# A fused attention and sparse feed-forward kernel: dummy products, a joined inverse, split block copies, another bank pair and a new order of work

**Profile.** How to read it: one execution, slowest core, us unless ns; L and a number is a source line. 1 busy time by engine, 2 the same in 40 slices (tenths; PEclk the granted TensorE clock), 3 DMA queues, 4 the chain that set the end, 5 groups by cost and what they waited for, 6 DMA issues and landing times.

```text
span 445.5 us, 5286 instructions
## 1 busy us (share of the span) xinstructions
PE 429.4 (96%) x1932; PEld 346.7 (78%) x1932; DVE 398.6 (89%) x491; ACT 247.7 (56%) x383; POOL 15.4 (3%) x20
## 2 busy tenths in 40 slices
PE   6989699999999999999999999999999999999987
PEld 2766488888788887888878887888878888788876
DVE  2499987999899898989899898998899898998996
ACT  2358454547735665639556467447646485454441
POOL 6000000000010000100001000100001000000010
PEclk9699989999999999999999999999999999999999
DMA  4950400110023100610014100411006000030013
GB/s 130 318 225 0 149 1 27 67 54 0 1 95 47 55 0 1 141 40 15 0 62 80 53 2 0 113 31 53 1 0 141 1 3 0 0 49 0 0 16 81
DMA packets 18009, 22.88 MB, mean 51 GB/s; under 512 B 5392, under 2 KB 11088, under 8 KB 17984
## 3 DMA queue, kind: packets, MB, share of 16 engines
q1 hardware_dynamic: 15104, 17.44, 11.7%
q0 software_dynamic: 2176, 4.26, 6.2%
q10 hardware_dynamic: 704, 0.85, 0.7%
HBM read 14.23 MB, written 8.32 MB: 51 GB/s over the span
## 4 chain that ended last, share of the span: by engine, by line
PE 78%; DVE 15%; issue 3%; DMA 1%; POOL 1%; ACT 0%; DVEq 0%
PE front_ps L381 9%; PE front_ps L382 8%; PE front_ps L383 8%; PE gate_ps L381 6%; PE gate_ps L382 6%; PE gate_ps L383 6%; PE up_ps L383 6%; PE up_ps L381 6%; PE up_ps L382 6%; PE down_ps L381 5%; PE down_ps L383 5%; PE down_ps L382 5%; PE front_ps L406 3%; DVE hid L997 2%; DVE xc_lo L949 2%
## 5 line engine op out<-in xcount | busy, mean ns | idle before, releaser
L699 ACT ACTIVATE silu<-gate_ps 128x512 f32<-128x512 f32 x64 | 37.8, 593 | 51.0 <-PE gate_ps L383 50.9
L381 PE MATMUL gate_ps<-h_lo,gate_hi 128*128 128x512 f32 x128 | 50.9, 398 | 2.2 <-DVE h_lo L987 2.2
L381 PE MATMUL up_ps<-h_lo,up_hi 128*128 128x512 f32 x128 | 50.4, 394 | 0.0
L382 PE MATMUL gate_ps<-h_hi,gate_lo 128*128 128x512 f32 x128 | 50.1, 392 | 0.0
L383 PE MATMUL up_ps<-h_hi,up_hi 128*128 128x512 f32 x128 | 50.1, 391 | 0.0
L383 PE MATMUL gate_ps<-h_hi,gate_hi 128*128 128x512 f32 x128 | 50.1, 391 | 0.0
L382 PE MATMUL up_ps<-h_hi,up_lo 128*128 128x512 f32 x128 | 50.1, 391 | 0.0
L997 DVE TENSOR_TENSOR hid<-silu,up_ps 128x512 f32<-128x512 f32 x64 | 43.0, 680 | 4.4 <-ACT silu L699 3.0
L381 PE MATMUL down_ps<-sparse,wd_hi 128*128 128x512 f32 (+1 forms) x120 | 45.8, 382 | 0.0
L382 PE MATMUL down_ps<-sparse,wd_lo 128*128 128x512 f32 (+1 forms) x120 | 45.8, 382 | 0.0
L383 PE MATMUL down_ps<-sparse,wd_hi 128*128 128x512 f32 (+1 forms) x120 | 45.8, 382 | 0.0
(11 more groups left out here) (182 smaller groups left out, 895.5 us busy)
## 6 DMA issues: line engine op xcount, KB each, us to landing
xcol<-in_x_cols SPq DMA_DIRECT2D x8, 512.0 KB, 4.0
xrow<-in_x_rows SPq DMA_DIRECT2D x7, 512.0 KB, 3.3
out_y<-x SPq DMA_DIRECT2D x7, 512.0 KB, 3.0
out_y<-y POOLq DMA_DIRECT2D x7, 512.0 KB, 6.2
hid<-in_w_gate SPq DMA_DIRECT2D x1, 1024.0 KB, 5.3
hid<-in_w_up SPq DMA_DIRECT2D x1, 1024.0 KB, 7.3
mag<-in_w_qkv ACTq DMA_DIRECT2D x1, 768.0 KB, 4.6
x<-in_x_rows SPq DMA_DIRECT2D x1, 512.0 KB, 5.1
```

The source lines that it names most:

```text
L381: nc.tensor.matmul(ps, w_hi, v_lo, start=start and n == 0, stop=False)
L382: nc.tensor.matmul(ps, w_lo, v_hi, start=False, stop=False)
L699: nc.scalar.activation(silu[:, b % 2], gate_ps[:, b % 2], ACT.Silu).then_inc(silu_made, 1)
```

**Old kernel.**

- median of 3 runs: 445.08 us (444.62 to 445.77)
- the profiled execution: 447.39 us, its span 445.5 us
- PE busy: 429.4 us (96%)
- VectorE (DVE) busy: 398.6 us (89%)
- ScalarE (ACT) busy: 247.7 us (56%)
- chain that ended last: PE 78%, DVE 15%, issue 3%

**Reference program.**

```python
# x: (128, 32, 256) f32
w = weights[conditions]                        # 128 blocks of 32x32
c = einsum('bct,bcd->bdt', x, w)               # cond
q, k, v = split(c @ W_qkv.T);  q, k = elu(q) + 1, elu(k) + 1
out = q * cumsum(k * v) / (q * cumsum(k) + 1e-9)      # over the 32 rows of a block
x = x + (out @ W_out.T) / 4                    # x1
h2 = x @ W.T + B_b @ (A_b @ x) * s_b           # adapter chosen per block
h = silu(h2 @ w_gate) * (h2 @ w_up)            # 256 -> 1024
h = h kept where |h| is among the 2 largest of each 4
x = x + h @ w_down
```

**Modification.**

- Head of PE: the first `keep_warm` has 38 dummy products in place of 24; ten more stand between `adapted(0)` and the first gate product; `project(1, "v1")` comes before `lora_in(0)`.
- The copies of the four blocks into `bdiag` for tile 0: two on DVE, two on ACT. On DVE they now stand ahead of the first two weight splits.
- From tile 1 on, `guess_inverse` takes one Ln and one Exp of 1024 columns in place of two of 512 each.
- Last step: the down product of tile 7 goes to `front_ps`, its last half to `down_ps` (before: the other way round), and only that half waits for tile 6's result to be copied out.
- A middle step of PE has `gate_up(i, 2)` ahead of `down(i - 1, 1)`; on ACT and DVE the order of the work is changed in the head and in all steps.

```diff
-                if m == 0 and not is_first(i):
+                if m == 0 and not is_first(i) and i < TILES - 1:
                     pe.wait_ge(y_made, KH * i)
+                bank = front_ps if i == TILES - 1 else down_ps
...
             def last_down(i, c):
+                if c == 1:
+                    pe.wait_ge(y_made, KH * i)
+                bank = down_ps if c == 1 else front_ps
...
                 project(t, "v0")
                 project(t, "v1")
+                gate_up(i, 2)
                 down(i - 1, 1)
-                gate_up(i, 2)
                 gate_up(i, 3)
...
-                keep_warm(front_bank(0, "cond0"), 24)
+                keep_warm(front_bank(0, "cond0"), 38)
...
                 keep_warm(front_bank(0, "xa"), 14, emptied=freed(1, "k0"))
+                project(1, "v1")
                 lora_in(0)
-                project(1, "v1")
                 adapted(0)
+                keep_warm(gate_ps[:, 0], 10, emptied=freed(0, "xa"))
...
+            def first_bdiag():
+                act.wait_ge(bdiag_zero, 1)
+                act.wait_ge(first_cond_in, 16 * GRP)
+                for j in range(BPG // 2, BPG):
+                    own = slice(C * j, C * (j + 1))
+                    nc.scalar.copy(bdiag[own, :, own], first_cond[own]).then_inc(first_bdiag_made, 1)
...
-                act.wait_ge(bottom_made, KH * t + d + 1)
-                if d == 0:
-                    act.wait_ge(phi_made, 4 * (t + 1))
-                nc.scalar.activation(guess[:, d], kcs[:, d], ACT.Ln, bias=eps[:]).then_inc(ln_made, 1)
-                act.wait_ge(ln_made, KH * t + d + 1)
-                nc.scalar.activation(guess[:, d], guess[:, d], ACT.Exp, scale=-1.0).then_inc(guess_made, 1)
+                act.wait_ge(bottom_made, KH * t + through(d))
+                act.wait_ge(phi_made, 4 * (t + 1))
+                nc.scalar.activation(guess[:, part], kcs[:, part], ACT.Ln, bias=eps[:]).then_inc(ln_made, count(d))
+                act.wait_ge(ln_made, KH * t + through(d))
+                nc.scalar.activation(guess[:, part], guess[:, part], ACT.Exp, scale=-1.0).then_inc(guess_made, count(d))
...
@@ step(i) of ACT
                 silu_gate(i, 1)
-                magnitude(i, 0)
+                silu_gate(i, 2)
                 exp_ln_set()
-                guess_inverse(t, 0)
-                guess_inverse(t, 1)
+                guess_inverse(t)
+                magnitude(i, 1)
                 silu_set()
-                silu_gate(i, 2)
-                magnitude(i, 1)
                 silu_gate(i, 3)
...
@@ head of ACT
                 split_weight(1)
+                first_bdiag()
                 cond_hi(0)
                 exp_ln_set()
                 phi_terms(0, 0)
                 phi_terms(0, 1)
+                split_weight(2)
                 phi_terms(0, 2)
+                split_weight(3)
+                split_weight(4)
                 phi_terms(0, 3)
-                split_weight(2)
-                split_weight(3)
...
@@ step(i) of DVE
+                hidden(i, 0)
                 select_keep(i - 1, 1)
-                hidden(i, 0)
...
                 hidden(i, 1)
+                hidden(i, 2)
                 ratio(t)
-                hidden(i, 2)
                 hidden(i, 3)
                 attn_lo(t)
-                hidden(i, 4)
                 select_compare(i, 0)
...
@@ head of DVE
+                first_bdiag()
                 split_weight(0)
                 split_weight(1)
-                first_bdiag()
```

More of the change, by code:

```diff
@@ L528, in down, with member @@
                     for h in range(KH):
-                        last = member(i, m, h, j, start=(m == 0 and j == 0), stop=(m == QB - 1 and j == MEMB - 1))
+                        last = member(i, m, h, j, bank, start=(m == 0 and j == 0), stop=(m == QB - 1 and j == MEMB - 1))
                     last.then_inc(down_made, 1)
-            def member(i, m, h, j, start, stop, c=None, bank=None):
+            def member(i, m, h, j, bank, start, stop, c=None):
                 out = slice(P * h, P * (h + 1))
                 sparse_hi, sparse_lo = sparse_pair(i, m)
-                return split_product((bank or down_ps)[:, h, columns(c)], [
+                return split_product(bank[:, h, columns(c)], [
                     (wd_hi[:, m, j, out], wd_lo[:, m, j, out], sparse_hi[:, j, columns(c)], sparse_lo[:, j, columns(c)])],
@@ L545, in last_down @@
                         for j in (2 * a, 2 * a + 1):
-                            last = member(i, QB - 1, h, j, start=c == 1 and j == 0, stop=j == MEMB - 1, c=c,
-                                          bank=front_ps if c else None)
+                            last = member(i, QB - 1, h, j, bank, start=c == 1 and j == 0, stop=j == MEMB - 1, c=c)
                         if a == 1:
@@ L659, in phi_terms, with guess_inverse @@
                 nc.scalar.activation(phi(t)[:, s // 2, s % 2], ps, ACT.Relu).then_inc(phi_parts, 1)
-            def guess_inverse(t, d):
+            def first_bdiag():
[4 more added lines that the diff above has]
+                    nc.scalar.copy(bdiag[own, :, own], first_cond[own]).then_inc(first_bdiag_made, 1)
+            def guess_inverse(t, d=None):
+                part = halves(d)
                 if is_first(t):
                     act.wait_ge(tables_ready, 3)
-                act.wait_ge(bottom_made, KH * t + d + 1)
-                if d == 0:
-                    act.wait_ge(phi_made, 4 * (t + 1))
-                nc.scalar.activation(guess[:, d], kcs[:, d], ACT.Ln, bias=eps[:]).then_inc(ln_made, 1)
-                act.wait_ge(ln_made, KH * t + d + 1)
-                nc.scalar.activation(guess[:, d], guess[:, d], ACT.Exp, scale=-1.0).then_inc(guess_made, 1)
+                act.wait_ge(bottom_made, KH * t + through(d))
[3 more added lines that the diff above has]
+                nc.scalar.activation(guess[:, part], guess[:, part], ACT.Exp, scale=-1.0).then_inc(guess_made, count(d))
             def attn_hi(t, d):
@@ L731, in first_step @@
                 silu_gate(0, 1)
+                silu_gate(0, 2)
                 magnitude(0, 0)
-                silu_gate(0, 2)
+                silu_gate(0, 3)
                 attn_hi(1, 0)
+                magnitude(0, 1)
                 attn_hi(1, 1)
-                magnitude(0, 1)
-                silu_gate(0, 3)
-                silu_gate(0, 4)
                 magnitude(0, 2)
                 magnitude(0, 3)
+                silu_gate(0, 4)
                 x1_hi_part(1, 0)
                 x1_hi_part(1, 1)
+                silu_gate(0, 5)
                 magnitude(0, 4)
-                silu_gate(0, 5)
+                silu_gate(0, 6)
                 xa_hi_part(1)
-                silu_gate(0, 6)
+                magnitude(0, 5)
                 sparse_hi_part(0, 0, 0)
+                silu_gate(0, 7)
                 h2_hi_part(1, 0)
-                silu_gate(0, 7)
-                magnitude(0, 5)
                 sparse_hi_part(0, 0, 1)
@@ L763, in step @@
                 sparse_hi_part(i - 1, 1, 0)
+                magnitude(i, 0)
+                sparse_hi_part(i - 1, 1, 1)
                 phi_terms(t, 2)
                 phi_terms(t, 3)
-                sparse_hi_part(i - 1, 1, 1)
                 silu_set()
                 silu_gate(i, 1)
-                magnitude(i, 0)
+                silu_gate(i, 2)
                 exp_ln_set()
-                guess_inverse(t, 0)
-                guess_inverse(t, 1)
+                guess_inverse(t)
+                magnitude(i, 1)
                 silu_set()
-                silu_gate(i, 2)
-                magnitude(i, 1)
                 silu_gate(i, 3)
+                magnitude(i, 2)
                 attn_hi(t, 0)
                 attn_hi(t, 1)
-                magnitude(i, 2)
                 magnitude(i, 3)
@@ L784, in step @@
                 x1_hi_part(t, 1)
-                silu_gate(i, 6)
-                down_out(i - 1)
                 xa_hi_part(t)
@@ L789, in step @@
                 magnitude(i, 5)
-                silu_gate(i, 7)
+                down_out(i - 1)
                 sparse_hi_part(i, 0, 0)
+                silu_gate(i, 6)
                 sparse_hi_part(i, 0, 1)
                 h2_hi_part(t, 0)
+                silu_gate(i, 7)
                 h2_hi_part(t, 1)
@@ L803, in last_step @@
                 silu_gate(TILES - 1, 2)
+                sparse_hi_part(TILES - 2, 1, 1)
                 magnitude(TILES - 1, 1)
-                sparse_hi_part(TILES - 2, 1, 1)
+                silu_gate(TILES - 1, 3)
                 magnitude(TILES - 1, 2)
-                silu_gate(TILES - 1, 3)
                 magnitude(TILES - 1, 3)
@@ L812, in last_step @@
                 magnitude(TILES - 1, 4)
+                silu_gate(TILES - 1, 7)
                 magnitude(TILES - 1, 5)
-                silu_gate(TILES - 1, 7)
                 magnitude(TILES - 1, 6)
@@ L835, in head @@
                 phi_terms(0, 1)
+                split_weight(2)
```

(67 more changed lines are left out.)

**After the run.** New time over old: 0.9933, so faster.

| | before | after |
|---|---|---|
| median (lowest to highest) | 445.08 us (444.37 to 445.85, 5 runs) | 442.04 us (441.72 to 442.90, 5 runs) |
| ratio | | 0.9933, 95% interval 0.9915 to 0.9952 |
| profiled execution, its span | 447.39, 445.5 us | 442.90, 441.1 us |

The change is 3.0 us faster by the medians; the forecast was 5.4 us (439.7 us, range 437.6 to 442.4). The two traces are 4.4 us apart, more than the medians, because the profiled execution of the kernel before was 2.3 us slower than its median, that of the kernel after only 0.9 us.

What follows compares the result with a forecast made beforehand. PE was taken to bound the kernel from about 56 us, before that a chain from PE's first products through VectorE. Terms 2.8 + 1.6 + 1.0 = 5.4 us took 445.1 to 439.7 us, range 437.6 to 442.4 (8 of 10).

Steps and rivals of the forecast that it cites:

- The start of the head: PE's first cond and projection products: fourteen more dummies keep full clock, shared copies start them earlier; 2.8 of 3.2 us counted.
- The shared copies: Head, tile 0's block copies split over two engines: bring PE's first cond products forward by about 0.5 us.
- The start of the gate products: Ahead of PE's first gate products: ten dummies fill 2.2 us of idling that let the clock fall; 1.6 us.
- The middle steps: Six PE waits of 0.25 us for the attention's low part: joined inverse and new order shorten them; 1.0 of 1.5 us.
- The last step: PE's 1.2 us wait for the copied result goes, but the end hangs on VectorE's selection: 0 us.
- The strongest way to the other side: New order makes PE wait about 1.2 us in each of six middle steps: 448 us; chance of slower 0.05.

**Why the prediction was right in sign and too large in size.**

The measured 442.04 us lies inside the range of 437.6 to 442.4 us by 0.4 us only. The sum behind the forecast was 5.4 us where 3.0 were won, and its errors partly cancel: the head was counted too large, the middle steps too small.

The kernel became 3.0 us faster (445.08 to 442.04 us), about half from the middle steps and half from the head. The changed middle steps alone took the kernel before from 445.79 to 444.09 us (ratio 0.9971, 0.9955 to 0.9987), the new dummy products alone to 444.19 us (0.9975, 0.9960 to 0.9990). Undoing only the joined logarithm and exponential in the changed kernel brought the period of a middle step from 51.23 back to 51.55 us (51.53 before), with PE's six waits for the attention's low part: that join is the main single cause, about 0.3 us in each of six steps. The new order of the middle steps without the join gave nothing; the join without the new order was not run.

**The start of the head, forecast 2.8 us: this is the step that failed.** The forecast took the half clock of the first cond products (tile 0's first products of PE; 3.75 us for 16 that took 1.95 us later on) from one trace, subtracted its whole cost from the median, priced fourteen more dummies at 0.213 us each, and counted 0.5 us for copies shared by two engines. That trace was of an execution of 447.39 us with a mean granted clock of 0.988. Of 23 later runs of the kernel before, one was at 0.988, twelve at 0.992 and ten at 0.996; the group at 0.996, 1.35 us faster than that at 0.992, has by this reading the loss at the gate products and little else, since the changed kernel without its ten dummies there ran at 0.996 in all six runs. The same head code with the same 24 dummies, in another execution, had the cond products at full clock and needed 2.05 us less up to tile 2. So the gain was there in some executions only, and mostly smaller. It was also partly spent, as the 38 dummies took 9.8 to 11.3 us by execution where 24 had taken 7.0 in the trace and the forecast added 3.0: in the trace after, the 38 dummies took 11.27 us and held PE until 12.46 us while the blocks were ready at 10.6, and with 32 of them the kernel took 441.68 us, 0.36 less. An estimate for the fourteen dummies: thirteen of 23 runs times 1.35 us, less 0.4 of overrun, is about 0.4 us; both sets of new dummies on the kernel before gave 1.1 to 1.6 us, of which 0.7 are the ten's, and that leaves 0.4 to 0.9. The new order of the head adds 0.4 us: from the first cond product to tile 2, the kernel after takes 77.78 us (12.30 to 90.08) and the kernel before with the dummies alone 78.21. The shared copies take 0.61 in place of 1.18 us, but with 38 or 32 dummies PE started at the end of the dummies and not of the copies in every trace, so their 0.5 us did not show. Together roughly 0.8 to 1.3 us where 2.8 were counted.

The Trainium skill, page "TensorE: Matmul & The Clock Gate", Part 1, says of the number of products at half clock at the start that "it's run-variable", with 6, 11 or 14 cold matmuls in the same kernel. The traces agree: the same 38 dummies took 9.79, 10.11, 10.58 and 11.27 us in four kernels.

**The start of the gate products, forecast 1.6 us: mechanism right, size 0.7.** This term took the start of the feed-forward part as waiting for nothing but the clock. Without the ten dummies the mean clock was 0.996 in all six runs, and the stretch from the first cond product to tile 2 took 78.54 us in place of 77.78. A full clock cannot give its 1.6 us there, because the third gate product needs the buffer that the first silu frees, and that silu stands behind the inverse of tile 1 and a table load. The timeline of ACT in the kernel after:

```profile
55.58 1.15 ACT L678 ACTIVATE guess<-kcs,scalars 128x1024 f32<-128x1024 f32 x1 [3.01 <-issue]
56.82 1.06 ACT L680 ACTIVATE guess<-guess 128x1024 f32<-128x1024 f32 x1
57.91 1.28 ACT L642 ACT_TABLE_LOAD   x1
59.20 1.09 ACT L709 ACTIVATE silu<-gate_ps 128x512 f32<-128x512 f32 x2
```

PE would have been ready at about 59.1 us and starts at 59.85. In the kernel before, PE at half clock came to this product at 62.97 us, after the silu (61.51 us), so the limit was hidden. The page "ScalarE: Activation LUTs", section "What ACT_TABLE_LOAD costs", of the Trainium skill counts about 1283 ns for the load and about 2.66 us with a drain for every switch. The load agrees (1.28 us); the drain does not show here, as Silu starts 1.32 us after Exp ends, and the measurement decides.

**The middle steps, forecast 1.0 us: mechanism right, size 1.3 to 1.8.** All but one of PE's six 0.25 us waits for the attention's low part went: a step is shorter by 0.30 us, six times (51.53 to 51.23 us), where 1.0 of 1.5 us was counted.

**The last step, forecast 0: the wait went and nothing was won, as forecast.** VectorE's selection sets the end; PE now waits 1.4 and 0.3 us for sparse parts in place of 1.2 us for the copied result. From tile 7's cond products to the end, the kernel with only the middle steps changed takes 94.52 us and the kernel after 94.87: the rest of the last step's changes seems to cost 0.3 us. Most of it (0.27 us) arises at one sparse part of VectorE, here first in the kernel with only the middle steps changed and then in the kernel after:

```profile
431.06 0.69 DVE L1052 TENSOR_TENSOR sparse<-hid,sparse 128x512 fp32r<-128x512 f32 x1
```

```profile
430.77 0.69 DVE L1063 TENSOR_TENSOR sparse<-hid,sparse 128x512 fp32r<-128x512 f32 x1 [0.21 <-issue]
```

That idle time of 0.2 us, which waits for nothing that the profile shows, stands in all five traces with the new last step and in none of the three with the old one. Bank pair and order weren't taken apart there, so its cause stays open.

The strongest way to the other side, a new wait in each middle step, did not occur: the period fell.

**What to carry to other kernels.**

Before a cost is subtracted from a median, ask whether the profiled execution is the median one: its own time beside the median (447.39 against 445.08 us here) and the mean granted clock tell it, and a loss at one idle gap may be there in half of the runs only. Dummy products should bridge the gap in the execution where they run fastest and still not outlast it where they run slowest: here 32 kept full clock in six of six runs and were no slower than 38, and 24 lost it in five of six. When PE gets faster at one place, look for the next thing it waits for there, as it may cap the gain (0.7 us of 1.6 here).

**What the runs showed of the hardware.**

- PE's granted clock has two levels here, 1.2 and 2.4 GHz. It fell after a gap of 2.2 to 2.4 us ahead of the gate products in the traces of all three kernels that have that gap (in one of them 1.2 us after PE had resumed), and by the mean clock of 0.996 in all six runs of one of them; after a gap of 2.35 us ahead of the cond products it didn't in two traces. After a fall, products ran at half clock for about 3.5 us (55.9 to 59.4 us in the kernel before) or about 6 us (12.05 to 18.0 us). The first dummy products, 0.43 us apart, went at the pace of half clock although the granted clock reads 1.00 there.
- ScalarE: one Ln and one Exp of 1024 columns took 1.16 and 1.06 us, of 512 columns 0.72 and 0.63 us each; joining a pair of each saves 0.35 us from first start to last end.
- VectorE and ScalarE copied two blocks of 32 x 128 each, side by side, in 0.61 to 0.69 us; VectorE alone took 1.18 us for four.
